# Both f16 halves in one transpose, and a new order of the small work in a graph-attention layer

## The edit

- The high and low halves of the tokens (`n16`), of the weighted exponentials (`parts`) and of the attention output (`a16`) are transposed by one DMA each, issued when the low half is ready, instead of by two.
- `n16` has two buffers, used in turn.
- `stack` is laid out so that each of its moves writes one contiguous piece in a partition; the keys' twelve moves at the start of a slot are spread over its first three steps, four in each.
- VectorE takes the maximum of the next graph ahead of the residual sum and of the statistics of layer norm, which move to the end of the slot before; it still follows the row sums.
- ScalarE normalises ahead of its rounding of the exponentials; several roundings and GpSimd's subtractions, and the transposes that follow them, stand elsewhere in their lists. The transpose of a unit's second attention half is issued in step 1 instead of 2, the value products are made in steps 0 and 2 instead of 1 and 2.
- The rounding of the last two of eight GELU outputs of a unit goes from ScalarE to VectorE.

```diff
@@ -84,7 +84,7 @@
         minus_mean = sb("minus_mean", [P, U])
         offset = sb("offset", [P, U])
         nrm = sb("nrm", [P, U * D])
-        n16 = sb("n16", [P, 2, U * D], F16)
+        n16 = sb("n16", [P, 2, 2, U * D], F16)
         nT = {1: sb("nT1", [P, 2, U, DC, P], F16), 2: sb("nT2", [P, 2, U, DC, P], F16)}
         adj_sb = sb("adj_sb", [P, U * P])
         adj_hi = [sb(f"adj_hi{p}", [P, U, P], F16) for p in range(2)]
@@ -94,7 +94,7 @@
         weight = [sb(f"weight{p}", [P, U, P]) for p in range(2)]
         qT = sb("qT", [P, 2, DC, T], F16)
         kT = sb("kT", [P, 2, DC, T], F16)
-        stack = sb("stack", [P, 2, 2, DC, HC, T], F16)
+        stack = sb("stack", [P, 2, 2, HC, DC, T], F16)
         v = [(sb(f"v_hi{p}", [P, U, H, VW], F16), sb(f"v_lo{p}", [P, U, H, VW], F16)) for p in range(2)]
         shift = sb("shift", [P, H], BF16)
         e32 = sb("e32", [P, W1])
@@ -224,11 +224,13 @@
                 sp.dma_start(adj_sb[:, :].rearrange("p (b k) -> p b k", k=P),
                              adj[u * U:(u + 1) * U, :, :].rearrange("b p k -> p b k")).then_inc(adj_loaded, 16)
 
-            def stack_up(u, m):
+            def stack_up(u, m, groups):
+
                 sp.wait_ge(qk_lo, u * 4 + 2 * m + 2)
-                for g, part in enumerate(((0, 1, 0), (0, 0, 1))[m]):
+                for g in groups:
+                    part = ((0, 1, 0), (0, 0, 1))[m][g]
                     for r in range(HC):
-                        sp.dma_start(stack[g * HD:(g + 1) * HD, u % 2, m, :, r, :],
+                        sp.dma_start(stack[g * HD:(g + 1) * HD, u % 2, m, r, :, :],
                                      (qT, kT)[m][r * HD:(r + 1) * HD, part, :, :])\
                             .then_inc((q_stacked, k_stacked)[m], 16)
@@ -238,25 +240,24 @@
                     sp.wait_ge(val, 2 * u)
                 if u > 0 and kind == 2:
                     sp.wait_ge(ff1_done, FC * u)
-                for part, ready in ((0, n16_hi), (1, n16_lo)):
-                    sp.wait_ge(ready, n + 1)
-                    sp.dma_start_transpose(nT[kind][:, part, :, :, :].rearrange("p u c t -> p (u c) t"),
-                                           n16[:, part, :]).then_inc(nT_loaded[kind], 16)
-
-            def transpose_part(b, part, ready):
-                sp.wait_ge(ready, b + 1)
-                if part == 0 and b >= 2:
+                sp.wait_ge(n16_lo, n + 1)
+                sp.dma_start_transpose(nT[kind][:, :, :, :, :].rearrange("p a u c t -> p (a u c) t"),
+                                       n16[:, n % 2, :, :].rearrange("p a n -> p (a n)")).then_inc(nT_loaded[kind], 16)
+
+            def transpose_parts(b):
+                sp.wait_ge(p_lo_ready, b + 1)
+                if b >= 2:
                     sp.wait_ge(mixed_done, b - 1)
-                sp.dma_start_transpose(parts_T[:, b % 2, part, :].rearrange("p (h q) -> p h q", q=P),
-                                       parts[:, b % 2, part, :]).then_inc(parts_T_loaded[b % 2], 16)
+                sp.dma_start_transpose(parts_T[:, b % 2, :, :].rearrange("p a (h q) -> p (a h) q", q=P),
+                                       parts[:, b % 2, :, :].rearrange("p a w -> p (a w)"))\
+                    .then_inc(parts_T_loaded[b % 2], 16)
 
             def transpose_att(p):
                 if p > 0:
                     sp.wait_ge(proj_done, p)
-                for part, ready in ((0, att_hi), (1, att_lo)):
-                    sp.wait_ge(ready, p + 1)
-                    sp.dma_start_transpose(aT[:, part, :, :, :].rearrange("p a c t -> p (a c) t"),
-                                           a16[:, part, :]).then_inc(aT_loaded, 16)
+                sp.wait_ge(att_lo, p + 1)
+                sp.dma_start_transpose(aT[:, :, :, :, :].rearrange("p a g c t -> p (a g c) t"),
+                                       a16[:, :, :].rearrange("p a n -> p (a n)")).then_inc(aT_loaded, 16)
 
             def store(w, m):
                 sp.wait_ge(out_ready, w * 2 + m + 1)
@@ -285,31 +286,28 @@
             transpose_norm(1, 0)
             sp.dma_start(raw_f1, Wf1.rearrange("(c p) n -> p c n", p=P)).then_inc(w_loaded[4], 16)
             sp.dma_start(raw_f2, Wf2.rearrange("(c p) n -> p c n", p=P)).then_inc(w_loaded[5], 16)
-            stack_up(0, 0)
-            stack_up(0, 1)
+            stack_up(0, 0, range(3))
+            stack_up(0, 1, range(3))
             load_x(2)
             transpose_norm(1, 1)
             load_adj(1)
-            stack_up(1, 0)
+            stack_up(1, 0, range(3))
 
             for s in range(SLOTS):
                 for j in range(U):
                     b = s * U + j
-                    if j == 0 and unit_runs(s + 1):
-                        stack_up(s + 1, 1)
+                    if j < 3 and unit_runs(s + 1):
+                        stack_up(s + 1, 1, (j,))
                     if j == 2 and unit_runs(s - 3):
                         store(s - 3, 0)
                     if unit_runs(s):
-                        transpose_part(b, 0, p_hi_ready)
-                    if j == 1 and unit_runs(s - 2):
+                        transpose_parts(b)
+                    if j == 0 and unit_runs(s - 2):
                         transpose_norm(2, s - 2)
-                    if unit_runs(s):
-                        transpose_part(b, 1, p_lo_ready)
+                    if j == 1 and unit_runs(s - 1):
+                        transpose_att(s * 2 - 1)
                     if j == 2 and unit_runs(s + 2):
                         transpose_norm(1, s + 2)
-                    if j == 2 and unit_runs(s - 1):
-                        transpose_att(s * 2 - 1)
-                    if j == 3 and unit_runs(s + 2):
                         load_adj(s + 2)
                     if j == 3 and unit_runs(s + 3):
                         load_x(s + 3)
@@ -318,7 +316,7 @@
                 if unit_runs(s):
                     transpose_att(s * 2)
                 if unit_runs(s + 2):
-                    stack_up(s + 2, 0)
+                    stack_up(s + 2, 0, range(3))
             for p in range(2):
                 sp.wait_ge(stored[p], 32 * (UNITS // 2))
@@ -346,7 +344,7 @@
 
             def norm_rest(n):
                 pool.wait_ge(n16_hi, n + 1)
-                pool.tensor_tensor(n16[:, 1, :], nrm[:, :], n16[:, 0, :], ALU.subtract).then_inc(n16_lo, 1)
+                pool.tensor_tensor(n16[:, n % 2, 1, :], nrm[:, :], n16[:, n % 2, 0, :], ALU.subtract).then_inc(n16_lo, 1)
 
             def add_bias(kind, u):
                 pool.wait_ge(normed, ln[kind, u] + 1)
@@ -394,20 +392,20 @@
                     b = s * U + j
                     if j == 0 and unit_runs(s - 2):
                         inv_std(ln[2, s - 2])
-                    if j == 1 and unit_runs(s - 2):
-                        norm_rest(ln[2, s - 2])
                     if j == 1 and unit_runs(s + 2):
                         inv_std(ln[1, s + 2])
+                    if j == 3 and unit_runs(s - 2):
+                        add_bias(2, s - 2)
+                    if unit_runs(s):
+                        p_rest(b)
+                    if j == 0 and unit_runs(s - 2):
+                        norm_rest(ln[2, s - 2])
+                    if j == 1 and unit_runs(s - 1):
+                        att_rest(s * 2 - 1)
+                    if j == 2 and unit_runs(s + 2):
+                        norm_rest(ln[1, s + 2])
                     if j == 2 and unit_runs(s + 1):
                         adjacency_rest(s + 1)
-                    if unit_runs(s):
-                        p_rest(b)
-                    if j == 2 and unit_runs(s + 2):
-                        norm_rest(ln[1, s + 2])
-                    if j == 2 and unit_runs(s - 1):
-                        att_rest(s * 2 - 1)
-                    if j == 3 and unit_runs(s - 2):
-                        add_bias(2, s - 2)
                     if j == 3 and unit_runs(s + 1):
                         weight_of(s + 1)
                 if unit_runs(s):
@@ -432,10 +430,10 @@
 
             def norm_part(n):
                 act.wait_ge(normed, n + 1)
-                if n > 0:
-                    kind, u = ln_order[n - 1]
-                    act.wait_ge(nT_loaded[kind], 32 * (u + 1))
-                act.activation(n16[:, 0, :], nrm[:, :], ACT.Copy).then_inc(n16_hi, 1)
+                if n > 1:
+                    kind, u = ln_order[n - 2]
+                    act.wait_ge(nT_loaded[kind], 16 * (u + 1))
+                act.activation(n16[:, n % 2, 0, :], nrm[:, :], ACT.Copy).then_inc(n16_hi, 1)
 
             def adjacency(u):
                 act.wait_ge(adj_loaded, u * 16 + 16)
@@ -461,8 +459,8 @@
 
             def val_part(u, m):
                 act.wait_ge(val, u * 2 + m + 1)
-                if m == 0 and u >= 2:
-                    act.wait_ge(mixed_done, (u - 1) * U)
+                if u >= 2:
+                    act.wait_ge(mixed_done, (u - 2) * U + 2 * m + 2)
```

(75 more changed lines are left out.)

## The computation

```python
normed = _layernorm(hidden, g1, b1)
q, k, v = heads(normed @ Wq + bq), heads(normed @ Wk + bk), heads(normed @ Wv + bv)
logits = jnp.einsum('bhnd,bhmd->bhnm', q, k) / math.sqrt(Hd) + (2.0 * adj - 1.0)
weights = jax.nn.softmax(logits, axis=-1) * (0.25 + 0.75 * adj)
weights = weights / jnp.maximum(weights.sum(axis=-1, keepdims=True), 1e-06)
attended = merge(jnp.einsum('bhnm,bhmd->bhnd', weights, v))
hidden = hidden + attended @ Wo + bo
h2 = _layernorm(hidden, g2, b2)
return hidden + jax.nn.gelu(h2 @ Wf1 + bf1, approximate=False) @ Wf2 + bf2
```

## Baseline

| | before |
|---|---|
| time, median of 3 runs (lowest to highest) | 953.49 us (949.61 to 958.82) |
| time of the profiled execution | 953.35 us |
| its span in the profile | 951.6 us |
| PE busy | 732.6 us (77%) |
| DVE, ACT, POOL busy | 562.0, 535.1, 422.7 us |
| mean granted TensorE clock, share of full speed | 0.893 |
| chain that ended last: PE, SPq, DVE, ACT, DMA, issue, POOL | 32, 20, 14, 12, 10, 7, 4% |
| DMA transposes issued | 128 parts_T, 64 nT, 64 aT |
| stack moves issued | 384 of 64.0 KB |

### Its profile

One profiled execution on the slowest core, in us unless ns is written; L12 is line 12 of the kernel. 1 busy time (PEld: TensorE's weight loads), 2 busy tenths in 40 slices (PEclk: granted clock), 3 DMA queues, 4 the chain that ended last, 5 costly groups with the idle time before them and its releaser, 6 DMA issues.

```text
span 951.6 us, 15608 instructions
## 1 busy us (share of the span) xinstructions
PE 732.6 (77%) x5876; PEld 474.5 (50%) x5876; DVE 562.0 (59%) x958; ACT 535.1 (56%) x758; POOL 422.7 (44%) x330
## 2 busy tenths in 40 slices
PE   4466655787878777787978879788787888988997
PEld 2333323364454645445454554545455463756665
DVE  4366664565756656575466645665675665775432
ACT  4344543565747556474655637466574856684553
POOL 4224544445462654545346442554646264446320
PEclk9768776899999999898898879799999999999999
DMA  7428555456364656638456473665536364738310
GB/s 225 113 72 174 128 128 113 112 126 141 83 141 106 122 122 132 124 84 127 102 121 133 98 130 92 109 136 133 132 91 138 105 129 97 141 63 145 67 45 23
DMA packets 299467, 109.46 MB, mean 115 GB/s; under 512 B 247552, under 2 KB 299136, under 8 KB 299392
## 3 DMA queue, kind: packets, MB, share of 16 engines
q1 hardware_dynamic: 298304, 107.42, 53.1%
q10 hardware_dynamic: 1088, 1.05, 0.3%
HBM read 16.13 MB, written 8.39 MB: 26 GB/s over the span
## 4 chain that ended last, share of the span: by engine, by line
PE 32%; SPq 20%; DVE 14%; ACT 12%; DMA 10%; issue 7%; POOL 4%; DVEq 0%; ACTq 0%; POOLq 0%
PE front L578 16%; PE ffo L675 8%; SPq L231 6%; SPq L243 6%; DMA nT<-n 5%; DMA aT<-a 5%; SPq L250 4%; PE back L578 4%; POOL parts L375 4%; DVE bn L784 4%; ACT e L473 3%; DVE h L869 3%; SPq L258 3%; ACT h L491 2%; DVE p L834 2%
## 5 line engine op out<-in xcount | busy, mean ns | idle before, releaser
L375 POOL TENSOR_TENSOR parts<-p,parts 128x1024 f16<-128x1024 f32 x64 | 136.0, 2125 | 308.6 <-ACT parts L479 308.6
L675 PE MATMUL ffo<-wf_hi,h 128*128 128x256 f16 x1024 | 195.3, 289 | 2.7 <-DVE hid L877 2.7
L869 DVE TENSOR_TENSOR h<-h 128x512 f16<-128x512 f32 x128 | 103.0, 813 | 147.5 <-ACT h L498 147.2
L578 PE MATMUL front<-nT,wf_hi 128*128 128x512 f16 x512 | 161.0, 398 | 0.0
L491 ACT ACTIVATE h<-front,bias_folded 128x512 f32<-128x512 f32 x128 | 87.5, 684 | 121.4 <-PE front L578 119.5
L675 PE MATMUL ffo<-wf_lo,h 128*128 128x256 f16 x512 | 148.1, 289 | 0.0
L834 DVE TENSOR_TENSOR p<-e,weight 128x1024 f32<-128x1024 f32 x64 | 100.2, 1566 | 56.0 <-ACT e L473 55.5
L675 PEld LDWEIGHTS ffo<-wf_hi,h 128*128 128x128 f16 x1024 | 106.5, 104 | 29.3 <-DVE hid L877 4.0
L479 ACT ACTIVATE parts<-p 128x1024 f16<-128x1024 f32 x64 | 67.4, 1053 | 71.8 <-DVE p L834 65.5
L578 PE MATMUL back<-wo_hi,aT 128*128 128x256 f16 x256 | 64.1, 335 | 53.0 <-DMA aT<-a 53.0
L615 PE MATMUL logit<-adj_hi,two_ident 128*128 128x512 f16 x128 | 52.8, 413 | 66.7 <-ACT e L473 55.7
(11 more groups left out here) (101 smaller groups left out, 1409.3 us busy)
## 6 DMA issues: line engine op xcount, KB each, us to landing
stack<-qT SPq DMA_DIRECT2D x192, 64.0 KB, 2.0
stack<-kT SPq DMA_DIRECT2D x192, 64.0 KB, 2.0
hid<-in_x SPq DMA_DIRECT2D x16, 512.0 KB, 4.7
out<-hid SPq DMA_DIRECT2D x32, 256.0 KB, 2.5
adj_sb<-in_adj SPq DMA_DIRECT2D x16, 256.0 KB, 3.1
h<-in_L_gnn_Wf SPq DMA_DIRECT2D x2, 1024.0 KB, 6.8
parts_T<-parts SPq DMA_TRANSPOSE x128, 3.2
nT<-n SPq DMA_TRANSPOSE x64, 2.9
```

What stands on the lines that cost most here:

```text
L375: pool.tensor_tensor(parts[:, b % 2, 1, :], p32[b % 2][:, :], parts[:, b % 2, 0, :], ALU.subtract)\
L578: mm = pe.matmul(dst, lhs, rhs, start=(n == 0), stop=(n == len(pairs) - 1))
L675: mm = pe.matmul(ffo[:, (j % 2) * D:(j % 2 + 1) * D], lhs, rhs, start=(f == 0 and n == 0), stop=(f == FC - 1 and n == 2))
L869: dve.tensor_tensor(h_lo[:, f, :], h32[:, f % 4, :], h_hi[:, f, :], ALU.subtract)\
```

## Forecast, written ahead of the run

TensorE was taken as the busiest engine, 732.6 of 951.6 us, idle mostly in three waits behind SyncE's in-order queue. Gains of 85 us less 20 left 65 to 70 us of 953: 887 us, 8 in 10 between 845 and 928.

## On the chip

Change in run time: -13.7%.

| | before | after |
|---|---|---|
| time, median of 4 runs (lowest to highest) | 955.48 us (949.61 to 958.82) | 823.72 us (821.53 to 825.36) |
| ratio, 95% interval | | 0.8625 (0.8575 to 0.8676) |
| span in the profile | 951.6 us | 819.7 us |
| PE busy, PE idle (span less busy) | 732.6, 219.0 us | 680.8, 138.9 us |
| mean granted TensorE clock | 0.893 | 0.963 |

A forecast was written before the change was run, and what follows sets the result against it.

The forecast's parts named there:

- the sum: TensorE's idle time: 40, 25 and 20 us freed, together 85, less 20 taken back, leaving 65 to 70 us of 953.
- the 20 us for the maximum: VectorE: statistics and residual moved from ahead of the maximum give about 1.5 us in each of 14 slots, 20 us.
- The attention transpose: TensorE's wait for the transposed attention output: issuing one step earlier hides nearly all of 53.0 us; 40 counted.
- Tokens' buffer and the dealt stack moves: ScalarE is freed of most of its 58.8 us waiting for token transposes; on TensorE 25 of 55.7 us counted.
- The transposes were costed per issue: SyncE's queue: about 1.3 us per issue whatever the columns, so 128 fewer transposes give the queue 166 us.
- 20 us were taken back for new waits: VectorE gets two more roundings per slot, low halves land later, cleared waits uncover the next: 20 us taken back.
- The feared loss: Merged transposes start some 2 us later; 64 steps each wait about 0.5 us more: some 985 us; slower by over 1%, 0.07.

## Looking back

### Why the prediction had the direction and not the size

The main cause of the gain is that TensorE no longer waits for the transposed attention output late in each slot. With this transpose alone moved one step earlier in the kernel before, the time fell from 953 to 884.7 us; with it alone moved back in the changed kernel, it rose from 823.7 to 904.4 us. The second cause is the second buffer for the f16 tokens, 30 us more on top of the first (884.7 to 854.6 us). ScalarE's new order in step 1 gave 12.5 us (to 842.1 us). The rest is 18 us: putting back the merged transposes alone cost about 8 us, and statistics, residual and value products together about 7 us; the dealt stack moves, VectorE's two roundings and the other new places were not tried alone.

The forecast was 887 us, from 65 to 70 us of idle time taken away. Measured was 823.7 us: 80.1 us less idle time and 51.8 us less busy time. The step that failed is the sum's silence on TensorE's clock; the 20 us for the maximum failed too, and without them the forecast would have been further off.

- **The attention transpose was forecast to free 40 of its 53.0 us of waiting.** The mechanism was right: that wait of TensorE is gone from the waits of the kernel after. The size was too small, mainly because only idle time was counted. In the run with this move alone TensorE's idle time fell by 49.6 us (219.0 to 169.4), and its busy time by 20.6 us (732.6 to 712.0), for the same 5876 matmuls.
- **The term that was left out is TensorE's clock.** No term of the sum stood for it, though the profile of before showed a mean granted clock of 0.893. After the change it is 0.963, and 1.00 from about 160 to 720 us; busy time for the same matmuls fell by 51.8 us, three quarters as much again as the 65 to 70 us of the forecast. Not all of it need be time gained: with the value products alone put back, TensorE was busy for 11.7 us more at a clock of 0.940, and the kernel took 824.2 us, against 823.7 us without that edit. So 51.8 us is the most that the clock was worth. With the transpose put back, a gap of 5.55 us was followed by matmuls of 256 columns at 0.42 us instead of 0.27 us, and the stretch's busy time was 26.27 us, against 23.40 us in the kernel after. The Trainium skill ("TensorE: Matmul & The Clock Gate", HAM oscillation — how this bites in real kernels) describes such a case: a wait for a DMA in every round of a loop lets the clock drop to half, and each round starts cold. The trace of the run with the transpose put back agrees: consecutive matmuls of 256 columns start about 0.21 us apart after the gap and 0.11 us ahead of it.
- **Tokens' buffer and the dealt stack moves: 25 of the 55.7 us of waiting for the exponential were counted.** The buffer alone gave 30 us in the kernel that already had the earlier attention transpose; the moves were not tried alone. The mechanism held: the wait for the exponential fell from 58.9 to 27.4 us there. That the size came near is in part luck. Idle time fell by only 18.0 us, as the wait for the maximum grew from 53.0 to 62.2 us, and the rest came as 9.7 us less busy time, which no term stood for.
- **The maximum ahead of statistics and residual was counted at 20 us.** This step failed. With statistics and residual put back ahead of the maximum, the kernel took 822.6 us, no more than without; with the value products put back as well, 830.6 us, and with those alone 824.2 us. So this order is worth some 6 us at most, and that was seen only with the value products back in steps 1 and 2. The wait for the maximum did fall from 57.9 to 38.8 us, but the next exponential is held by another branch: GpSimd's two subtractions and its offset, then ScalarE's normalisation and three roundings. A shorter wait on one branch into a meeting point is no gain where the other branch ends later.
- **The transposes were costed per issue, 1.3 us each, so that merging should give the queue 166 us.** The trace before showed 1.25 us for 512 columns and 1.26 us for 1024, and that did not carry to 2048 columns: one merged issue took 2.00 us, and 1.51 us where two of 512 columns were joined. By the medians the transposes hold the queue for about 244 us instead of 325 us, so it got back about 81 us. The sum had no term for this, and it was worth little: with all transposes split again and the rest kept, the kernel took 832.1 us, so merging gives about 8 us.
- **20 us were taken back for new waits.** The waits that grew did so by about 31 us in all: tokens' transposes 10.9 to 20.7 us, keys' stack 10.3 to 16.7 us, VectorE's output sum 2.7 to 11.3 us, and 6.4 us of idle time for which the trace shows no wait. Idle time fell by 80.1 us net, against 65 to 70 us forecast; this part of the sum was near.
- **The feared loss, that a merged transpose lands later and each step waits, to 985 us,** did not come. It does land later, 4.5 us after its issue instead of 3.2 us, but its consumer runs two steps on, and no wait of TensorE for the transposed exponentials (`parts_T`) is among those of the kernel after.

### What to carry to other kernels

A wait of TensorE that comes back in every round can cost its idle time and also what the clock loses behind it: look at the granted clock of the stretch after the gap, and price the busy time at full clock too. Here busy time fell by 52 us beside the 80 us of idle time. Such a loss counts in full only where TensorE is what the next step waits for; with the value products put back, 11.7 us of it cost nothing. In a pipeline of in-order engines, first look for the transfer that is issued just ahead of its consumer, as moving that one transpose, with its rounding and subtraction, a step earlier was worth about half of this whole rewrite (68 of 132 us). Of two branches that meet, only the later one is worth shortening, and undoing each part of a change alone tells which parts carried it.

### What the runs showed of the hardware

- By the medians, the issue of a DMA transpose cost SyncE 1.25 us for 128x512 and 1.26 to 1.30 us for 128x1024 f16 elements, but 1.51 us for 128x1024 in a merged pair of halves and 2.00 to 2.11 us for 128x2048. Landing took 2.5 us for 512 columns, 2.9 to 3.2 us for 1024, 4.4 us for 1024 in a merged pair and 4.2 to 4.5 us for 2048.
- TensorE's matmuls ran at half speed behind some single gaps: in the kernel before, two 512-column products behind 3.27 us of idle time took 1.03 us where they took 0.61 us elsewhere, and behind 5.55 us, with the attention transpose put back, 256-column products started 0.21 us apart instead of 0.11 us. In the kernel after, with no gap over 1.8 us between 172 and 686 us, the clock stayed at 1.00. In the Trainium skill's terms ("TensorE: Matmul & The Clock Gate", Part 1: The HAM clock gate) these are the two states of 1.2 and 2.4 GHz, and the trace agrees: 0.21 us against 0.11 us is a factor of about two.
- The length of a gap alone did not decide. In the kernel before, the same 3.27 us were followed by full speed in other slots (0.61 us for the two products at 423.03 us). With value products, statistics and residual put back, the step behind such a gap took 8.6 us in one slot and 10.0 us in another, at granted clocks of 0.91 and 0.76. With the value products alone put back, gaps of 1.96 us were followed by half speed in some slots (1.03 us for the two products) and by full speed in others (0.61 us).
